# Early-fusion block on one core: a step's three score units moved to the head of the step

**Trace summary.** One profiled execution on the slowest core, in us unless ns is written; L12 is line 12 of the kernel. 1 busy time (PEld: TensorE's weight loads), 2 busy tenths in 40 slices (PEclk: granted clock), 3 DMA queues, 4 the chain that ended last, 5 costly groups with the idle time before them and its releaser, 6 DMA issues.

```text
span 1805.4 us, 50736 instructions
## 1 busy us (share of the span) xinstructions
PE 1693.1 (94%) x14070; PEld 1296.7 (72%) x14070; DVE 1404.8 (78%) x5150; ACT 1130.5 (63%) x2665; POOL 759.6 (42%) x586
## 2 busy tenths in 40 slices
PE   3789999999999999999999999999999999999995
PEld 2457777777777777777777777777777777777765
DVE  5887788887888878788888878888878888787742
ACT  1366666666666666667666666666666666666661
POOL 4124544344454434445434445443434544344322
PEclk9599999999999999999999999999999999999997
DMA  4221222222122222212222212222221222222110
GB/s 118 61 87 58 84 87 87 83 75 87 55 83 86 89 80 77 79 61 87 82 88 75 83 63 78 87 85 84 76 87 55 83 86 88 80 75 72 60 40 15
DMA packets 169074, 138.42 MB, mean 77 GB/s; under 512 B 29673, under 2 KB 160283, under 8 KB 169019
## 3 DMA queue, kind: packets, MB, share of 16 engines
q1 hardware_dynamic: 169040, 138.00, 24.1%
HBM read 22.73 MB, written 10.91 MB: 19 GB/s over the span
## 4 chain that ended last, share of the span: by engine, by line
PE 60%; SPq 12%; issue 10%; DVE 8%; DMA 4%; ACT 4%; POOL 1%; DVEq 1%; ACTq 0%; POOLq 0%
PE bank L1055 28%; PE slot L1006 16%; SPq L404 11%; PE bank L1027 10%; DMA q_aug<-max_rows 3%; PE slot L1008 3%; DVE slot L795 2%; PE bank L1065 2%; ACT probsT L628 1%; PE bank L1038 1%; DVE xT_low L787 1%; ACT xT_high L596 1%; DVE qk_parts L907 1%; DVE row_max L795 1%; PE bank L1047 1%
## 5 line engine op out<-in xcount | busy, mean ns | idle before, releaser
L795 DVE CUSTOM_DVE_ANT_0 slot<-slot,dist 128x333 f32<-128x333 f32 (+1 forms) x1536 | 734.6, 528 | 86.3 <-PE slot L1006 72.1
L628 ACT ACTIVATE probsT<-slot 128x333 f32<-128x333 f32 (+1 forms) x1536 | 584.2, 444 | 260.0 <-PE slot L1008 255.2
L1006 PE MATMUL slot<-k_aug,q_aug 96*128 96x333 bf16 (+1 forms) x1536 | 354.1, 312 | 24.0 <-DMA k_aug<-qk_parts 22.8
L1006 PE MATMUL slot<-q_aug,k_aug 108*128 108x333 bf16 (+1 forms) x1536 | 348.5, 308 | 12.7 <-DMA q_aug<-max_rows 9.4
L497 POOL TENSOR_TENSOR act_T_low<-relu_T,act_T_high 128x666 fp32r<-128x666 f32 x128 | 206.9, 1616 | 186.5 <-ACT relu_T L666 98.1
L1027 PE MATMUL bank<-probsT,v_sb 128*32 128x333 f32 (+1 forms) x3072 | 242.2, 447 | 0.3 <-DVE x L871 0.3
L541 POOL TENSOR_TENSOR x<-x,h_mid 128x768 f32<-128x768 f32 x32 | 58.5, 1828 | 387.1 <-DVE x L871 387.1
L795 DVE DVE_READ_ACCUMULATOR2_ANT row_max<- 128x1 f32 (+1 forms) x1536 | 211.9, 138 | 0.0
L1008 PEld LDWEIGHTS slot<-diagonal,ident_bf 128*128 128x128 bf16 (+1 forms) x1536 | 161.0, 105 | 61.0
L1006 PEld LDWEIGHTS slot<-q_aug,k_aug 108*128 108x128 bf16 (+1 forms) x1536 | 142.5, 105 | 83.3 <-issue 33.9
L1008 PE MATMUL slot<-diagonal,ident_bf 128*128 128x128 bf16 (+1 forms) x1536 | 202.1, 212 | 0.0
(11 more groups left out here) (125 smaller groups left out, 3327.6 us busy)
## 6 DMA issues: line engine op xcount, KB each, us to landing
q_aug<-qk_parts SPq DMA_DIRECT2D x768, 41.6 KB, 2.2
k_aug<-qk_parts SPq DMA_DIRECT2D x768, 41.6 KB, 2.2
v_sb<-v_next SPq DMA_DIRECT2D x32, 768.0 KB, 4.1
h_old<-h_bias SPq DMA_DIRECT2D x32, 384.0 KB, 2.7
imgA<-x_dram SPq DMA_DIRECT2D x32, 256.0 KB, 3.9
out_dram<-x SPq DMA_DIRECT2D x32, 256.0 KB
imgB<-x_dram SPq DMA_DIRECT2D x32, 128.0 KB, 3.7
imgB<-x_dram SPq DMA_DIRECT2D x32, 112.0 KB, 2.8
```

The costliest lines, as they stand in the source:

```text
L628: last = act.activation(probsT[0:rows(t), h % RING, t, :], slot[k][0:rows(t), i, 0:S], ACT.Exp, scale=slope(h))
L795: last = dve.tensor_tensor_reduce(slot[k][0:rows(t), i, 0:S], slot[k][0:rows(t), i, 0:S], dist[0:rows(t), (2 - t) * P:(2 - t) * P + S], 1. ...
L1006: last = pe.matmul(slot[k][0:rows(t), i, 0:S], lhs, rhs, start=True, stop=(what == "max"))
```

**Starting point.**

| | before |
|---|---|
| median of three runs | 1803.47 us |
| profiled execution | 1807.19 us |
| its span | 1805.4 us |
| granted TensorE clock, mean | 0.982 |
| TensorE matmuls busy | 1693.1 us (94%) |
| VectorE busy | 1404.8 us (78%) |
| ScalarE busy | 1130.5 us (63%) |
| GpSimd busy | 759.6 us (42%) |
| chain that ended last | PE 60%, SPq 12%, issue 10%, DVE 8%, DMA 4%, ACT 4% |

**Computes.**

```python
h = concat([clip(sum(abs(conv2x2(x))), 0, 1), txt], axis=1)        # (32, 333, 256)
qkv = layernorm(h) @ W_qkv.T + b_qkv                               # 16 heads of 16
scores = q @ k.T / 4;  bias = -slope[h] * |i - j|
h = h + (softmax(scores + bias) @ v) @ W_out.T + b_out
def bitlinear(x, w):                                               # w becomes -1, 0, 1 times a row scale
    scale = clip(mean(abs(w), axis=1), 1e-5); tern = clip(round(w / scale), -1, 1)
    return x @ (tern * scale).T                                    # forward value
z = layernorm(h)
r = relu(bitlinear(z, w_fc) + gate * (z @ v.T @ fast_b.T @ u.T))
h = h + bitlinear(r * r, w_proj)
```

**Patch.** The table ORDER is rewritten: in each of the 16 steps the three score units stand first, in their old order, and all other pieces follow, in their old order. Units, slots, banks, semaphores and every instruction stay.

```diff
 ORDER = {
-    0: [0, "pv3", "xt0", 1, "xt1", 2, "mt1", "low_bv"],
-    1: [0, 1, "otok3", "y2", 2],
-    2: [0, 1, "ont1", "qk0", 2],
-    3: [0, 1, "proj0", "*scales1", "*tern0", "*split", 2],
-    4: [0, 1, "*wo", "qk1", "proj1", "*high0", "mt2", "low01", 2, "*norm2"],
-    5: [0, "*middle0", "pv0", 1, 2],
-    6: [0, "qk2", "*normalize2", "qk3", "*tern2", "otok0", 1, "*tern1", 2],
-    7: [0, "v01", 1, "x2t0", 2, "*split", "*high1", "low23", "x2t1"],
-    8: [0, "low45", "*edges", 1, 2, "*tern3", "pv1", "ffn0", "mt3"],
+    0: [0, 1, 2, "pv3", "xt0", "xt1", "mt1", "low_bv"],
+    1: [0, 1, 2, "otok3", "y2"],
+    2: [0, 1, 2, "ont1", "qk0"],
+    3: [0, 1, 2, "proj0", "*scales1", "*tern0", "*split"],
+    4: [0, 1, 2, "*wo", "qk1", "proj1", "*high0", "mt2", "low01", "*norm2"],
+    5: [0, 1, 2, "*middle0", "pv0"],
+    6: [0, 1, 2, "qk2", "*normalize2", "qk3", "*tern2", "otok0", "*tern1"],
+    7: [0, 1, 2, "v01", "x2t0", "*split", "*high1", "low23", "x2t1"],
+    8: [0, 1, 2, "low45", "*edges", "*tern3", "pv1", "ffn0", "mt3"],
     9: [0, 1, 2, "*middle1", "ffn1"],
-    10: [0, 1, "ffn2", "low67", "otok1", "w1t0", 2, "*square0", "w1t1", "ffn3"],
-    11: [0, "*square2", 1, "v2", "ffn4", "*round2", 2, "ffn5", "*scales2", "*proj0", "*square4", "ffn6", "*split",
+    10: [0, 1, 2, "ffn2", "low67", "otok1", "w1t0", "*square0", "w1t1", "ffn3"],
+    11: [0, 1, 2, "*square2", "v2", "ffn4", "*round2", "ffn5", "*scales2", "*proj0", "*square4", "ffn6", "*split",
         "w1t2"],
     12: [0, 1, 2, "ffn7", "scale2", "*square6"],
-    13: [0, "mt0", 1, "*round6", 2, "*proj1", "w1t3", "*norm1", "pv2", "w2t0"],
+    13: [0, 1, 2, "mt0", "*round6", "*proj1", "w1t3", "*norm1", "pv2", "w2t0"],
     14: [0, 1, 2, "ont0", "w2t1", "y0"],
     15: [0, 1, 2, "*split", "y1", "w2t2", "otok2", "w2t3", "*normalize1"],
 }
```

**Effect.** Run time went up by 3.8%.

With the units at the head the kernel took 1871.31 us (median, 1870.15 to 1873.62) beside 1803.9 us before: a ratio of 1.0377, 95% interval 1.0359 to 1.0395, or 67 us more. The profiled execution has a span of 1869.8 us and a mean granted clock of 0.984 (before 0.982), so the clock has no part in it.

The account below looks back on a forecast made before the run. TensorE, almost always busy, was taken to bound the kernel, with its chain also passing through the loads behind high0. 1.3 + 0.7 + 0.2 - 0.6 = 1.6 us times 31 images, about 50 us, gave 1852 us (1812 to 1892).

Parts of the forecast that it names:

- What sets the path: Head of step 8: TensorE waits about 1 us an image for loads queued behind high0, so delaying high0 delays step 8.
- the rival of a faster kernel: Before step 4 VectorE catches up, high0 comes sooner, step 8's wait largely goes: about 1780 us; chance of faster 0.07.
- The max unit ahead of high0, 0.9 us: Step 4: the second max unit, 0.89 us on VectorE, now stands ahead of high0 and delays it.
- The exp unit ahead of proj0, 0.4 us: Step 3: an exp unit, about 0.4 us on TensorE, delays proj0, whose drain VectorE needs before step 4's maxima.
- step 0, 0.7 us: Step 0: mt1 reuses xt0's bank; the two units that filled this gap leave it, costing about 0.7 us an image.
- Steps 10 and 11, 0.2 us: Steps 10 and 11: bank waits may add 0.2 us an image.
- 0.6 us an image given back: VectorE: units that come earlier remove its idle time and so may give back about 0.6 us an image.

**Why the prediction was right, and where it wasn't.**

The changed kernel took 1871.31 us, 67 us more than before; 1852 us (1812 to 1892) had been forecast. The direction, the path and most of the terms held; one term failed, and one pair is right only as a sum.

The main cause: VectorE's cast high0 comes 1.90 us later in the image (17.50 us behind the head of step 0 instead of 15.60), and TensorE's unit 1 of step 8, which needs the loads behind this cast, 1.92 us later. That is 1.92 of the 2.27 us that an image loses. About 0.9 us of it is the max unit that now stands ahead of the cast.

- **What sets the path: right.** The prediction said that VectorE's cast high0 in step 4 starts twelve loads on SyncE's queue and then the load of the maxima, which the exp unit of step 8 (unit 1, scores for ScalarE's exponential) waits for, so that every delay of high0 delays step 8. The distance from the end of high0 to that unit is 10.41 us before and 10.43 us after. Moving high0 alone by 1.09 us in the kernel before moved that unit by 1.09 us, and cost 54 us (1854.7 us), of which about 20 us came from TensorE's granted clock, which fell behind the longer wait in about every second image. That the waits for the loads nearly went in the changed kernel (22.8 and 9.4 us before, 2.6 and 1.0 after), as the rival of a faster kernel had it, is no gain: TensorE comes later to step 8, the loads don't come sooner.
- **The max unit ahead of high0, 0.9 us: right.** With step 4 alone put back in its old order, high0 came 0.91 us earlier, though only 13 us came back, for a reason given below. With steps 3 to 7 all put back, high0 came 0.90 us and step 8's exp unit 0.91 us earlier, and 30 of the 67 us came back (1840.86 us). This is the largest single cause.
- **The exp unit ahead of proj0, 0.4 us, and step 0, 0.7 us: right as a sum, by the trace, and in part by luck.** Step 0 takes 0.60 us more, and VectorE's drain of proj0 comes 1.03 us later, which leaves about 0.4 us for the exp unit (with 0.08 us of steps 1 to 3 in it). But behind that drain VectorE's split of the maxima meets two GpSimd subtractions, one after the other, that start 13.3 us behind the head of step 0 in both kernels. Before, the split ends with the first (14.44 us), after with the second (15.46): 1.02 us later, one whole subtraction, which happens to be as much as the drain is late. No run got either of the two back alone: with pv3 between xt0 and mt1, step 0 took 0.52 us less and step 4 0.51 more, since VectorE then waited for both subtractions; with step 0 in its old order the next step took 1.15 us more; and with steps 3 to 7 in their old order the drain came only 0.13 us earlier and the split no sooner.
- **Steps 10 and 11, 0.2 us: right.** Step 10 takes 0.23 us more, step 11 the same. In step 10 two products now follow each other in one bank with only a short fill between (7.4 us of waits for ScalarE's relu).
- **0.6 us an image given back: this step failed.** The prediction expected that units which come earlier save idle time of VectorE and so time. That idle time did not fall but rose, from 401 to 453 us of the span (1405 of 1805 us busy before, 1417 of 1870 after). Behind step 8's exp unit the image takes 0.35 us longer (26.84 instead of 26.49), where the 0.2 of steps 10 and 11 less the 0.6, had it fallen there, would have made it 0.4 shorter. Only the rest of step 8 and step 14 gave anything there (0.16 and 0.18 us), and against them stand 0.23 us in step 10, 0.07 in step 13 and 0.41 in step 12, whose own order is unchanged. The cause of the last, by the trace and by no run of its own, is again GpSimd. VectorE at the end of step 11 (first fence), GpSimd (second), and TensorE in step 13 (third), kernel after:

```profile
937.11 0.58 DVE L819 TENSOR_TENSOR max_rest<-row_max,max_parts 128x12 f32<-128x12 f32 x1
...
938.40 0.51 DVE L795 CUSTOM_DVE_ANT_0 slot<-slot,dist 128x333 f32<-128x333 f32 x1
```

```profile
936.04 1.62 POOL L497 TENSOR_TENSOR act_T_low<-relu_T,act_T_high 128x666 fp32r<-128x666 f32 x1 [1.07 <-DVE act_T_high L945]
```

```profile
939.58 0.45 PE L1006 MATMUL slot<-q_aug,k_aug 108*128 108x333 bf16 x2 [0.40 <-DVE row_max L795]
```

L819 (a piece of the split of the maxima) takes 0.17 us before and 0.58 here, ending 0.03 us behind GpSimd's L497; the max unit behind it starts 0.41 us late, and step 13 waits 0.40 us for its slot. So the sum is 1.92 us up to step 8's exp unit (0.60, 0.4 and 0.9) and 0.35 us behind it, 2.27 us an image and not 1.6, and over 30 images that is the 67 us. Without the 0.6 the forecast sum would have been 2.2 us an image; that this is so near 2.27 is in part luck, as it has no term for step 12.

An image took 52.98 us before, and not the 53.1 that the prediction gave; nothing in its sum hung on that.

**What the prediction didn't see.** With every step's units at its head, a slot is used again after exactly one step, and any VectorE work in between that takes longer shows on TensorE: step 6 waits 0.78 us for the slot that VectorE empties behind the layer norm. (A slot is the PSUM buffer of a score unit.) These waits rose from 1.9 to 48.7 us, in steps 5, 6 and 13. Those ahead of step 8 run beside the wait for the loads and end within about 0.35 us of it, so they are no second loss on top; but they take its place when only the loads are freed. The one of step 13 is the 0.40 us above. With step 4 alone put back, only 13 us came back (1858.46 us), as step 5 then waited for its third slot.

**What stays open.** What the exp unit of step 3 and step 0 would each be worth without the GpSimd subtractions in the way wasn't tried, nor was step 12 without them. Their shares above are read from the trace.

**What to carry to other kernels.**

Where one engine's order also feeds a queue of transfers, price a moved piece by what it stands in front of: a 0.9 us piece ahead of the cast that starts the loads cost 0.9 us an image, although no work was added. With rotating buffers, compare the work that lies between two uses of the same buffer on both engines; an order that mixes late units in one step with early units in the next can be worse than either (1890 us with step 0 alone put back, where all steps old take 1804 and all new 1871). Where a small instruction waits out a longer one of another engine that starts at a time of its own, a delay ahead of it costs in whole instructions: 0.43 us won ahead of the split of the maxima brought nothing, as it still ended with the same GpSimd subtraction. A saving of idle time on an engine is worth something only if its next deadline moves, which needs to be shown before it is put in a sum.

**What the runs showed of the hardware.**

A small VectorE instruction with two inputs in SBUF (128x12, in the split of the maxima) waits out a GpSimd instruction that is under way: 0.17 us became 0.58 us beside GpSimd's L497 (128x666), and 0.72 and 0.59 us beside the two subtractions (128x512), each time with an end within 0.03 us of GpSimd's. The Trainium skill, page "SBUF — State Buffer", section "SBUF: two separate sides", says that VectorE and GpSimd share a pair of ports, that a VectorE instruction with two SBUF inputs needs it against a GpSimd instruction that reads SBUF, and that whichever starts first holds it for its whole instruction while the other blocks; these traces agree, with 0.58 us in place of 0.17.

With high0 alone moved in the kernel before, TensorE had one long idle time of 1.69 to 1.82 us an image, and the granted clock fell to 0.50 (1.2 of 2.4 GHz) for about 3.4 us behind this idle time in about every second image. There step 8 took 6.1 us instead of 4.7. Where the clock fell the idle time was 1.71 to 1.82 us and where it did not 1.69 to 1.79 us, so equal idle times had either outcome; what decides isn't shown. In the changed kernel, whose idle time is spread over several shorter waits, the clock stayed at 1.00 around step 8.
